# Windowed attention of a tokenizer restaged on both partition halves, and an expert stage in wider token tiles

## The edit

Tokenizer: the two windows of a step sit on partitions 0 to 63 and 64 to 127, so that each softmax operation covers 128 partitions and half the elements; the matmuls of scores, transposes and values take turns over row and column groups; queries and values of step i+2 and the scores of step i+1 are issued ahead; the transposes become matmuls with the identity. The step's loop is unrolled. The first 512 tokens' pixels and the patch weights are loaded first, under a semaphore of their own, and the patch matmuls wait for that one alone. Expert stage: six tiles of 376 tokens in place of eight of 282; the 64-row matmuls of a pair are issued together; the down projection does its 128-column part first, its two 64-column parts last.

```diff
--- before.py
+++ after.py
@@ -263,35 +263,34 @@
...
-        yb = s.sb("yb", [P, KD, WT])
-        qk = s.sb("qk", [128, 2, QC, WT])
-        v = s.sb("v", [NIMG, 2, QC * 128])
-        mx = s.sb("mx", [NIMG, 4, 6])
-        sx = s.sb("sx", [NIMG, 4, 6, NIMG])
-        ex = s.sb("ex", [NIMG, 4, 6, NIMG])
-        pT = s.sb("pT", [NIMG, 24, NIMG])
+        qk = s.sb("qk", [128, 2, 2, QC, WT])
+        v = s.sb("v", [128, 2, QC * 128])
+        mx = s.sb("mx", [128, 4, QC])
+        ex = s.sb("ex", [128, 4, QC, NIMG])
+        pT = s.sb("pT", [128, 4 * QC, NIMG])
...
+        firsts = [(wp[:, :, :], dr["wp"])] + [(pix[:, k:k + 2, 0:NB], dr["pix"][:, k:k + 2, 0:NB]) for k in (0, 2, 4)]
+        loads = [(pix[:, :, NB:NI], dr["pix"][:, :, NB:NI]), (vec[:, :, :], dr["tok_vec"]),
...
-            pe.wait_ge(loaded, ALL)
+            pe.wait_ge(first, 16 * len(firsts))
             with pe.Fori(0, NL) as i:
...
                 mm.then_inc(patch_summed, 1)
+                pe.wait_ge(loaded, ALL)
...
-            with pe.Fori(0, NW) as i:
-                pe.wait_ge(yb_ready, i + 1)
...
+
+            def queries(i):
+                if i:
+                    pe.wait_ge(qk_ready, 2 * i)
                 for a in range(2):
                     for c in range(QC):
                         for k in range(KD):
                             mm = nc.tensor.matmul(PS[:, a, c * WT:(c + 1) * WT], wqk[:, k, a, c * 128:(c + 1) * 128],
...
+            def score(i):
+                pe.wait_ge(qk_ready, 2 * i + 2)
+                if i:
+                    pe.wait_ge(pT_ready, i)
+                for c in range(QC):
+                    for w in range(2):
+                        at = slice(w * NIMG, (w + 1) * NIMG)
+                        for j in range(4):
+                            rows = slice(HP * j, HP * j + DH)
+                            mm = nc.tensor.matmul(PS[at, 4 + j, c * NIMG:(c + 1) * NIMG], qk[rows, i % 2, 0, c, at],
+                                                  qk[rows, i % 2, 1, c, at], start=True, stop=True)
+                            if c == QC - 1 and w == 1:
+                                mm.then_inc(scored, 1)
+
+            def turn(i):
+                pe.wait_ge(probs, i + 1)
+                for n in range(4 * QC):
+                    for w in range(2):
+                        at = slice(w * NIMG, (w + 1) * NIMG)
+                        mm = nc.tensor.matmul(PS[at, 4 + n // 6, n % 6 * NIMG:(n % 6 + 1) * NIMG],
+                                              ex[at, n // QC, n % QC, :], C.ident[at, at], start=True, stop=True)
+                        if n == 4 * QC - 1:
+                            mm.then_inc(turned, 1)
+
+            def mix(i):
+                pe.wait_ge(pT_ready, i + 1)
+                pe.wait_ge(v_ready, min(i + 2, NW))
+                if i:
+                    pe.wait_ge(oT_ready, i)
+                    pe.wait_ge(x2_ready, i)
...
+                    at = slice(w * NIMG, (w + 1) * NIMG)
+                    for c in range(QC):
+                        for j in range(4):
+                            mm = nc.tensor.matmul(PS[HP * j:HP * (j + 1), 2 + w, c * NIMG:(c + 1) * NIMG],
+                                                  v[at, i % 2, (4 * c + j) * HP:(4 * c + j + 1) * HP],
+                                                  pT[at, j * QC + c, :], start=True, stop=True)
+                            if w == 1 and c == QC - 1:
+                                mm.then_inc(mixed, 1)
...
+            def project(i):
...
+                        mm = nc.tensor.matmul(PS[0:P, 3, (2 + m) * WT:(3 + m) * WT], wo[:, c, m * P:(m + 1) * P],
                                               oT[:, c, :], start=c == 0, stop=c == QC - 1)
                 mm.then_inc(projected, 1)
+
+            pe.wait_ge(y1_ready, NL)
+            queries(0)
+            values(0)
+            score(0)
+            queries(1)
+            values(1)
+            for i in range(NW):
+                turn(i)
+                mix(i)
+                if i + 1 < NW:
+                    score(i + 1)
+                project(i)
+                if i + 2 < NW:
+                    queries(i + 2)
+                    values(i + 2)
             with pe.Fori(0, NL) as i:
                 ff.pe(nc, pe, i + NL, x2[:, :, ds(i * NB, NB)])
...
+            biases(0)
+            for i in range(NW):
+                dve.wait_ge(scored, 4 * (i + 1))
                 nc.vector.reduce_max(mx[:, :, :], sc, AX.X).then_inc(maxed, 1)
...
+                if i:
+                    dve.wait_ge(turned, 2 * i)
+                nc.vector.tensor_tensor(ex[:, :, :, :], sc, bcast(mx[:, :, :], 3, wide), ALU.subtract)\
+                    .then_inc(shifted, 1)
+                if i:
+                    residual(i - 1)
                 dve.wait_ge(exped, i + 1)
                 nc.vector.reduce_sum(mx[:, :, :], ex[:, :, :, :], AX.X).then_inc(summed, 1)
...
+                nc.vector.tensor_tensor(ex[:, :, :, :], ex[:, :, :, :], bcast(mx[:, :, :], 3, wide), ALU.mult)\
+                    .then_inc(probs, 1)
+                if i + 1 < NW:
+                    biases(i + 1)
...
+    TL = 4 * TW
+    NTILE = N // TL
...
-            def gate_up(H):
+            def remainders(H):
                 i, u, b = H // HT, H % HT, H % 3 * 2
...
                     pe.wait_ge(gu_ready, H - 2)
-                nc.tensor.matmul(PS[:, b, 0:PAIR], wb[0:HI, w], xb[0:HI, cols(i)], start=True, stop=False)
-                nc.tensor.matmul(PS[:, b + 1, 0:PAIR], wb[HI:128, w], xb[HI:128, cols(i)], start=True, stop=False)
-                nc.tensor.matmul(PS[:, b, 0:PAIR], wg[:, w], xa[:, cols(i)], start=False, stop=True)\
+                nc.tensor.matmul(PS[:, b, 0:TL], wb[0:HI, w], xb[0:HI, cols(i)], start=True, stop=False)
+                nc.tensor.matmul(PS[:, b + 1, 0:TL], wb[HI:128, w], xb[HI:128, cols(i)], start=True, stop=False)
+
+            def gate_up(H):
+                i, u, b = H // HT, H % HT, H % 3 * 2
+                w = slice(u * 128, (u + 1) * 128)
+                nc.tensor.matmul(PS[:, b, 0:TL], wg[:, w], xa[:, cols(i)], start=False, stop=True)\
                     .then_inc(gate_summed, 1)
-                nc.tensor.matmul(PS[:, b + 1, 0:PAIR], wu[:, w], xa[:, cols(i)], start=False, stop=True)\
+                nc.tensor.matmul(PS[:, b + 1, 0:TL], wu[:, w], xa[:, cols(i)], start=False, stop=True)\
                     .then_inc(up_summed, 1)
...
                 for o in range(2):
-                    nc.tensor.matmul(PS[HI * o:HI * (o + 1), 7, 0:PAIR], wdb[:, 2 * r + o, :],
-                                     hid[:, (2 * R + o) % 4, :], start=r == 0, stop=r == NPR - 1)
-                for o in range(2):
-                    mm = nc.tensor.matmul(PS[:, 6, 0:PAIR], wda[:, 2 * r + o, :], hid[:, (2 * R + o) % 4, :],
-                                          start=r == 0 and o == 0, stop=r == NPR - 1 and o == 1)
-                mm.then_inc(down_done, 1)
+                    nc.tensor.matmul(PS[:, 6, 0:TL], wda[:, 2 * r + o, :], hid[:, (2 * R + o) % 4, :],
+                                     start=r == 0 and o == 0, stop=r == NPR - 1 and o == 1)
+                nc.tensor.matmul(PS[0:HI, 7, 0:TL], wdb[:, 2 * r, :], hid[:, 2 * R % 4, :],
+                                 start=r == 0, stop=r == NPR - 1).then_inc(down_even, 1)
+                nc.tensor.matmul(PS[HI:128, 7, 0:TL], wdb[:, 2 * r + 1, :], hid[:, (2 * R + 1) % 4, :],
+                                 start=r == 0, stop=r == NPR - 1).then_inc(down_odd, 1)
 
...
             for R in range(NTILE * NPR):
+                remainders(2 * R)
+                remainders(2 * R + 1)
                 gate_up(2 * R)
                 gate_up(2 * R + 1)
...
 
```

More of the change, by code:

```diff
@@ L265, in tokenizer @@
         bqk = s.sb("bqk", [128, 2, QC])
-        bv = s.sb("bv", [NIMG, QC * 128])
+        bv = s.sb("bv", [128, QC * 128])
         pos = s.sb("pos", [P, KD, NIMG])
@@ L282, in tokenizer @@
         ff = FeedForward(s, NB, PS, 2, ff1, b1, ff2)
-        loaded, patch_summed, y1_ready, gained = s.sems(
-            "loaded", "patch_summed", "y1_ready", "gained")
-        yb_ready, qk_summed, qk_ready, v_summed, v_ready, scored, maxed, shifted, exped, summed, inverted, probs, \
+        first, loaded, patch_summed, y1_ready, gained = s.sems(
+            "first", "loaded", "patch_summed", "y1_ready", "gained")
+        qk_summed, qk_ready, v_summed, v_ready, scored, maxed, shifted, exped, summed, inverted, probs, \
             turned, pT_ready, mixed, oT_ready, projected, x2_ready, h_ready = s.sems(
-                "yb_ready", "qk_summed", "qk_ready", "v_summed", "v_ready", "scored", "maxed", "shifted", "exped",
+                "qk_summed", "qk_ready", "v_summed", "v_ready", "scored", "maxed", "shifted", "exped",
                 "summed", "inverted", "probs", "turned", "pT_ready", "mixed", "oT_ready", "projected", "x2_ready",
@@ L290, in tokenizer @@
```

(122 more changed lines are left out.)

22 lines of the change are left out of this document (10 added, 12 removed).

## The computation

```python
def sparse_attn(y):                      # tokenizer, 1024 image tokens
    nW = N // WIN
    qkv = (y @ qkv_w + qkv_b).reshape(B, nW, WIN, 3, NH, dh)
    q, k, v = (qkv[:, :, :, 0], qkv[:, :, :, 1], qkv[:, :, :, 2])
    scores = jnp.einsum('bwqhd,bwkhd->bwhqk', q, k) * dh ** (-0.5)
    a = jax.nn.softmax(scores, axis=-1)
    o = jnp.einsum('bwhqk,bwkhd->bwqhd', a, v).reshape(B, N, D)
    return o @ proj_w + proj_b
identity = x
x = ff(x)                                # ff: 192 -> 768, gelu, 768 -> 192
x = sparse_attn(x) + identity
x = ff(x) + x
...
def _L0_ffn_ref(x, ...):                 # expert stage, 2256 tokens
    probs = jax.nn.softmax(x @ router_w, axis=-1)
    gates, idx = jax.lax.top_k(probs, TOPK_ROUTED)
    gates = gates / jnp.sum(gates, axis=-1, keepdims=True)
    dense_g = jnp.sum(jax.nn.one_hot(idx, n_exp, dtype=x.dtype) * gates[..., None], axis=-2)
    g = jax.nn.silu(jnp.einsum('bsd,edh->bseh', x, w_gate))
    u = jnp.einsum('bsd,edh->bseh', x, w_up)
    expert_out = jnp.einsum('bseh,ehd->bsed', g * u, w_down)
    routed = jnp.einsum('bse,bsed->bsd', dense_g, expert_out)
    shared = jax.nn.silu(x @ ws_gate) * (x @ ws_up) @ ws_down
    alpha = jax.nn.sigmoid(x @ sg_w + sg_b)
    return alpha * shared + (1.0 - alpha) * routed
```

## The kernel as it stood

| what | us |
|---|---|
| time, median of three | 3929.49 (3917.51 to 3929.74) |
| profiled execution | 3924.98, its span 3923.2 |
| whole span: TensorE busy, VectorE busy, ScalarE busy | 3367.0 (86%), 2320.6 (59%), 1598.4 (41%) |
| one attention step: scores on TensorE; maximum, shift on VectorE; exponential on ScalarE | 2.47; 1.75, 1.94; 1.48 |
| then sum, reciprocal, product on VectorE | 1.75, 0.30, 1.96 |
| then transposes on TensorE; copy on ScalarE; product with values on TensorE | 2.74; 1.44; 4.04 |
| then copy on ScalarE; projection on TensorE; residual on VectorE | 0.49; 2.88; 0.61 |
| head of a step: queries and keys, values on TensorE | 2.94, 2.79 |
| expert stage, 2400 to 2600 us of the span: TensorE busy share, granted clock | 100%, 1.00 |

### One profiled run, no edit

How to read it: one execution, slowest core, us unless ns; L and a number is a source line. 1 busy time by engine, 2 the same in 40 slices (tenths; PEclk the granted TensorE clock), 3 DMA queues, 4 the chain that set the end, 5 groups by cost and what they waited for, 6 DMA issues and landing times. The chain is left out here.

```text
span 3923.2 us, 57389 instructions
## 1 busy us (share of the span) xinstructions
PE 3367.0 (86%) x21101; PEld 2447.0 (62%) x21101; DVE 2320.6 (59%) x2683; ACT 1598.4 (41%) x3675; POOL 1517.5 (39%) x1027
## 2 busy tenths in 40 slices
PE   5666789989999998999899699997899999997088
PEld 2454366667676666666667455554677777775088
DVE  0233169999999999999999323333254444553100
ACT  1211256666666666666666211111133333332122
POOL 0000046666666666666666000000233333331511
PEclk9765899999999999999999679998699999996589
DMA  2000022232222222232222111110122222222378
GB/s 74 0 0 0 21 96 95 95 110 91 95 90 84 86 103 90 95 110 98 95 95 94 58 40 40 40 37 17 58 77 77 78 78 79 78 79 84 87 224 241
DMA packets 131367, 312.81 MB, mean 80 GB/s; under 512 B 22727, under 2 KB 84981, under 8 KB 130565
## 3 DMA queue, kind: packets, MB, share of 16 engines
q1 hardware_dynamic: 123102, 303.89, 23.8%
q0 software_dynamic: 8112, 6.79, 0.7%
HBM read 290.85 MB, written 19.72 MB: 79 GB/s over the span
## 5 line engine op out<-in xcount | busy, mean ns | idle before, releaser
L917 POOL TENSOR_TENSOR ssm_hc<-ssm_hs,ssm_cb 128x1128 f32<-128x1128 f32 x384 | 989.9, 2578 | 492.5 <-DVE ssm_hs L983 481.8
L983 DVE TENSOR_TENSOR_SCAN ssm_hs<-ssm_da,PS 128x1128 f32<-128x1128 f32 x384 | 958.9, 2497 | 18.1 <-ACT ssm_da L837 1.2
L694 PE MATMUL PS<-ssm_hc,all_identity 128*128 128x282 f32 x3088 | 838.5, 420 | 68.9 <-DVE ssm_gt L988 56.2
L694 PEld LDWEIGHTS PS<-ssm_hc,all_identity 128*128 128x128 f32 x3088 | 595.5, 197 | 266.3 <-DVE ssm_gt L988 63.8
L837 ACT ACTIVATE ssm_da<-ssm_dt,ssm_vc 128x282 f32<-128x282 f32 x1544 | 682.1, 518 | 101.8 <-DVE ssm_hs L983 101.2
L975 DVE TENSOR_TENSOR PS<-PS,ssm_bb 128x1128 f32<-128x1128 f32 x385 | 506.2, 1315 | 0.0
L1845 POOL TENSOR_TENSOR att_wvt<-att_tilt,att_v 128x512 f32<-128x512 f32 x192 | 202.3, 1054 | 502.3 <-PE PS L1642 499.6
L1638 PE MATMUL PS<-att_eT,att_wvt 128*128 128x141 f32 x1536 | 288.7, 311 | 0.0
L1638 PEld LDWEIGHTS PS<-att_eT,att_wvt 128*128 128x128 f32 x1536 | 212.4, 193 | 51.3 <-issue 19.4
L1891 DVE TENSOR_TENSOR att_minus<-PS,att_rb 128x282 f32<-128x282 f32 x192 | 86.8, 452 | 253.5 <-PE PS L1642 251.2
L1732 ACT ACTIVATE att_dif<-att_dif 128x141 f32<-128x141 f32 x384 | 119.4, 315 | 243.4 <-DVE att_dif L1899 243.4
(11 more groups left out here) (358 smaller groups left out, 5406.5 us busy)
## 6 DMA issues: line engine op xcount, KB each, us to landing
ssm_cb<-ssm_rows SPq DMA_DIRECT2D x132, 564.0 KB, 7.4
ssm_bb<-ssm_rows SPq DMA_DIRECT2D x132, 564.0 KB, 3.7
att_rb<-att_rows SPq DMA_DIRECT2D x256, 211.5 KB
sw_wi<-in_sw_wi SPq DMA_DIRECT2D x33, 576.0 KB, 5.2
sw_wo<-in_sw_wo SPq DMA_DIRECT2D x33, 576.0 KB, 6.2
moe_gb<-moe_gate_rows SPq DMA_DIRECT2D x32, 282.0 KB, 5.0
sw_slots<-sw_empty SPq DMA_DIRECT2D x3, 2123.0 KB, 14.9
sw_xt<-sw_slots SPq DMA_DIRECT2D x33, 193.0 KB, 5.9
```

Source lines behind the costliest of these rows:

```text
L694: mm = nc.tensor.matmul(y, C.ident[:, :], hc[u % RB][:, i * PAIR:(i + 1) * PAIR], start=q == 0 and i == 0, stop=q == UC - 1 and i == SQ - 1)
L917: nc.gpsimd.tensor_tensor(hc[u % RB][:, :], hs[u % RB][:, :], cb[p][:, SQ * q:SQ * q + SQ, :].rearrange("p a t -> p (a t)"), ALU.mult).the ...
L983: nc.vector.tensor_tensor_scan(out=hs[u % RB][:, :], data0=da[u % RB][:, :], data1=dbx[u % 2], initial=0.0, op0=ALU.mult, op1=ALU.add).the ...
```

## Timing with the edit

The kernel now needs 6.1% less time.

The kernel after takes 3688.72 us (median of four) against 3929.61 us for the kernel before on the same chip: a ratio of 0.9392, 95% interval [0.9366, 0.9419]. The forecast was 3760 us with a range down to 3715 us, so the gain of about 240 us is larger than any that it allowed. From the page of the kernel after: its span, the engines' busy time, and the granted clock in 40 slices.

What follows compares the result with a forecast made beforehand. TensorE or a chain through all engines was taken to bound each touched part; gains of 119 (attention), 36 and 4 (experts) and 10 us (loading) sum to 169 us, so 3760 us, range 3715 to 3815.

Steps and rivals of the forecast that it cites:

- the earlier start of the patch matmuls: Loading: patch matmuls, which had waited for every load until 27.79 us, now run under the loads, a gain of 10 us.
- The forecast of a step: Attention: chain of 14.7 us plus about 1 us of hand-overs gives 15.7 us; attention 138 us, a gain of 119 us.
- a mean granted clock of 0.64: Attention: the clock granted in the kernel before; a denser TensorE should be granted no less.
- Filling and draining: Attention: 12 us to fill and drain, added to the steps to make 138 us.
- uncovered weight load: Expert stage: 54 x 0.8 us against 72 x 1.1 us of weight load left uncovered, a gain of about 36 us.
- the forecast's own rate: Expert stage: a 512-column matmul record takes 0.436 us, so 282 columns should take 0.24 us; streaming over the stage stays the same.
- The head: Head of the expert stage: two tiles less gain some 4 us.
- The forecast's strongest case for a slower kernel: Attention and experts: half clock holds, alternating groups leave weight loads uncovered, larger gate tiles stall experts: 3945 us; slower 0.03.

## Looking back

### Why the prediction was wrong

The direction was right and nearly all of the gain's places were, but the time was 3688.7 us where 3760 us had been forecast with a lower bound of 3715. The main cause of the measured gain is the tokenizer's attention: it fell from 257.5 to 85.8 us, 172 of the 242 us between the two profiles. The expert stage gave 64.7 us and the earlier start of the patch matmuls 10.

**The step that failed: carrying the old matmul durations into the new chain.** The attention does eight steps, each a chain from scores through softmax and transposes to the product with the values. The forecast of a step, 15.7 us, took scores, transposes and values product at 2.47, 2.74 and 4.04 us from the kernel before, 9.25 us of the step. They measured 0.78, 1.61 and 0.77 us, 3.16 us in all, and that difference of 6.1 us is nearly the whole gap between 15.7 and the measured 9.5. Two things hide in the old numbers. The first accounts for about 1.6 us of the 6.1, the second, with the new placing of the two windows, for about 4.5: with the steps in sequence the three still took 0.78 us at full and 2.83 and 1.12 us at half clock, 4.73 in all.

- *The old transposes and values product ran at half clock.* The forecast quoted a mean granted clock of 0.64 for the stretch, yet used durations from the slow part as if they were fixed costs. (The old scores, 2.47 us, ran at 1.00.) In the kernel before TensorE idles about 9.5 us in each softmax and the windows show 0.50 after it. With the steps in sequence, as before, but everything else changed, the new transposes too ran at 0.50 and took 2.83 us, hardly other than the old ones' 2.74; with useless matmuls put into that idle time the clock was 1.00, they took 1.61 us, and the kernel became 28 us faster with more work (3734.7 against 3762.45 us). The Trainium skill says in "TensorE: Matmul & The Clock Gate", What's actually happening, that the slow clock is the default state and activity releases it. These traces agree: 0.50 after 5.2 us without a matmul, 1.00 with the wait filled.
- *Taking turns over row and column groups lets small matmuls run at once.* With the overlap kept and the loops exchanged back, so that each group's matmuls follow one another, and read in a step at full clock, scores, transposes and values product take 1.75, 2.83 and 1.51 us and the step 12.3 us: 2.8 us lost. At the rate of a 512-column record (0.436 us) 64 columns alone would take 54 ns, an estimate; the old scores took 51 ns a record, the new ones 16, so at least three must run at a time. The forecast named the alternation only as a danger (weight loads left uncovered) and gave it no gain. The Trainium skill has the gain in the same page, Part 3 (packing small matmuls): tiles at different positions of the array work concurrently. Here the order of issue alone gave a factor of 2.2 for the scores and 1.8 for the transposes; for the values product it was 2.0, but there the exchange also changed how the two windows follow each other.

**What set the step.** The forecast let the chain through all engines set it and TensorE's other work hide in the wait. The hiding is right, and with the short matmuls the two paths nearly tie: the softmax's last product ends at 150.61 us, and the next transposes start at 150.89, when TensorE has issued the values of a later step. So TensorE's own sequence, 8.55 us busy and one wait of 0.94 us for the copy of the transposed probabilities, sets the step of 9.5 us by some 0.3 us. Halving the softmax operations by using 128 partitions came as forecast (0.96 us for the maximum, 0.84 for the exponential). Filling and draining took 85.8 - 8 x 9.5 = 9.8 us against 12.

**How the attention's gain divides**, by putting parts back one on another: steps in sequence and groups one by one, 199.6 us; taking turns added, 170.9; idle time filled, 137.8; overlap instead of filling, 85.8. So from 257.5 us the partition halves and small edits took about 58 us, taking turns 29, and overlap 85, of which some 33 is the clock alone. With overlap kept, giving up the turns cost 37 us (122.7 against 85.8): eight times 2.8 us at full clock, and most of the rest in stretches where the clock fell to a half although TensorE hardly waited. The parts are not independent: each is worth more or less by the clock that the others leave.

**Experts.** The expert stage computes pairs of hidden blocks, and a pair is matmul streaming plus weight loads left uncovered. The model was right and its sizes low. The forecast took 1.1 us of uncovered weight load per pair, paid 54 times and not 72, and 0.8 us after the reordering. With the order of before and tiles of 376 tokens, a pair takes 6.83 us; streaming by the forecast's own rate is 18 x 376 / 512 x 0.436 = 5.76 us, so 1.07 us is uncovered, as much as before. In the new order 6.24 us leaves 0.48 us, not 0.8. That puts the loop's gain at 51.3 us in place of 36: 28 by the order and 23 by the wider tiles, where the forecast's terms give 16 and 20. The head gained 13.4 us in place of 4; it has two tiles fewer and its granted clock was 0.66 against 0.56, which was not isolated.

**The other side.** The forecast's strongest case for a slower kernel (3945 us) had the half clock hold through the attention and the alternating matmuls leave weight loads uncovered. The granted clock there was 0.94, against 0.65 with the same matmuls in sequence, and the alternation made the matmuls shorter. The larger gate tiles did not stall the experts for long: one wait of 15.4 us at the start against 13.5.

### What to carry to other kernels

Before a matmul's duration goes into a forecast, read the granted clock of its own few microseconds, not of the stage: one that follows a long wait of TensorE may take half the time once the wait is gone. Small matmuls on different row or column groups of the array should be issued in turns over the groups and not group by group; where all of a 128-row form and all of a 64-row form are needed, keep each form together instead. When a stage is one chain through all engines, overlap pays twice, by the hidden work and by the clock. But read the clock after the change as well: without the turns it fell in some steps in spite of the overlap.

### What the runs showed of the hardware

Exchanging two loops took the 48 score records of 64 columns from 1.75 to 0.78 us at full clock, 16 ns a record. Adding 4.73 us of useless matmuls to a step shortened it from 20.5 to 16.5 us. Idle time is not all that lowers the clock: with the matmuls group by group and the overlap kept, a stretch of 15.17 us with 14.27 us of TensorE busy was granted 0.73. Half the clock did not double these matmuls: in turns, transposes took 2.83 against 1.61 us and the values product 1.12 against 0.77. Matmul records of 376 columns over 128 rows follow each other about 0.32 us apart as long as the form stays, which is 376/512 of the 0.436 us of 512 columns; three changes fewer per pair of hidden blocks between 64-row, 64-column and full form (three in place of six) were worth 0.6 us.
